# A fused recurrent block on one core: the head's operations reordered, epsilon folded into the statistics

**Profiler page.** How to read it: one execution, slowest core, us unless ns; L and a number is a source line. 1 busy time by engine, 2 the same in 40 slices (tenths; PEclk the granted TensorE clock), 3 DMA queues, 4 the chain that set the end, 5 groups by cost and what they waited for, 6 DMA issues and landing times.

```text
span 663.2 us, 21916 instructions
## 1 busy us (share of the span) xinstructions
PE 527.3 (80%) x7164; PEld 405.1 (61%) x7164; DVE 539.7 (81%) x3176; ACT 485.3 (73%) x3655; POOL 300.9 (45%) x533
## 2 busy tenths in 40 slices
PE   4677788888888888888888888888888888888673
PEld 2565666666666666666666666566666666666552
DVE  6556888888888888888888888888888888887777
ACT  3677777777777777877777777777777777777741
POOL 2433444544444455444444544444554444544332
PEclk9999999999999999955555555555555555555555
DMA  7000000000000000000000000000000000000000
GB/s 197 14 2 6 11 2 11 9 10 10 11 5 7 11 10 9 11 9 6 7 9 11 10 10 10 7 6 11 9 10 10 11 3 9 10 10 9 10 2 12
DMA packets 15319, 8.94 MB, mean 13 GB/s; under 512 B 1314, under 2 KB 15076, under 8 KB 15204
## 3 DMA queue, kind: packets, MB, share of 16 engines
q1 hardware_dynamic: 15204, 7.54, 4.0%
HBM read 3.48 MB, written 2.10 MB: 8 GB/s over the span
## 4 chain that ended last, share of the span: by engine, by line
PE 59%; ACT 32%; issue 4%; DVE 2%; POOL 1%; DMA 1%; POOLq 0%; SPq 0%; DVEq 0%; ACTq 0%
PE U L1068 15%; PE ZP L1072 13%; ACT guess L449 10%; PE DN L1068 9%; PE Z L1068 7%; ACT HF L438 7%; ACT h_near L439 6%; PE TA L1068 5%; PE TA L1169 5%; PE Z L1072 3%; PE DN L1169 2%; PE ZP L1068 1%; ACT post_a_hi L454 1%; ACT xn_hi L454 1%; ACT pre_g L466 1%
## 5 line engine op out<-in xcount | busy, mean ns | idle before, releaser
L1068 PEld LDWEIGHTS Z<-guess,wh_parts 128*128 128x128 bf16 x3069 | 161.4, 105 | 214.6 <-issue 174.1
L449 ACT ACTIVATE guess<-ZP 128x4 f16<-128x4 f32 x1023 | 177.4, 173 | 133.4 <-PE ZP L1072 131.7
L1072 PE MATMUL ZP<-h_near,wh_low 128*128 128x4 f16 x1023 | 167.8, 164 | 108.8 <-ACT h_near L439 103.9
L551 DVE TENSOR_TENSOR h_lo<-HF,guess 128x4 f16<-128x4 f32 x1024 | 165.2, 161 | 100.5 <-ACT HF L438 80.1
L1068 PE MATMUL Z<-guess,wh_parts 128*128 128x4 f16 x3069 | 226.5, 167 | 0.0
L439 ACT ACTIVATE h_near<-Z 128x4 f16<-128x4 f32 x1024 | 172.8, 169 | 0.0
L1072 PE MATMUL Z<-h_lo,wh_low 128*128 128x4 f16 x1023 | 167.8, 164 | 0.0
L438 ACT ACTIVATE HF<-Z 128x4 f32<-128x4 f32 x1024 | 161.8, 158 | 0.0
L1095 PEld LDWEIGHTS <-wh_low 128*128 128x128 f16 x1023 | 141.3, 138 | 7.9
L1107 PEld LDWEIGHTS <-wh_low 128*128 128x128 f16 x1023 | 106.5, 104 | 0.0
L354 POOL TENSOR_TENSOR n_r<-n_mv,p_mhalf 128x1 f32<-128x1 f32 x64 | 35.3, 552 | 65.5 <-DVE n_mv L570 65.5
(11 more groups left out here) (276 smaller groups left out, 1333.6 us busy)
## 6 DMA issues: line engine op xcount, KB each, us to landing
result<-X SPq DMA_DIRECT2D x32, 64.0 KB, 1.5
emb_before<-emb SPq DMA_DIRECT2D x30, 62.0 KB
X<-x SPq DMA_DIRECT2D x3, 512.0 KB, 7.2
emb_before<-emb SPq DMA_DIRECT2D x30, 2.0 KB
X<-x SPq DMA_DIRECT2D x1, 448.0 KB, 4.0
w<-w_up_t SPq DMA_DIRECT2D x1, 256.0 KB, 3.4
w<-w_down_t SPq DMA_DIRECT2D x1, 256.0 KB, 3.7
wmats<-window_mats SPq DMA_DIRECT2D x1, 192.0 KB, 4.7
```

Of the source, the lines that this page charges most:

```text
L449: nc.scalar.activation(guess[par][:, cols], (Z[par] if first else ZP)[:, cols], ACT.Tanh).then_inc(guess_ready, 1)
L551: nc.vector.tensor_tensor(h_lo[par][:, cols], HF[:, cols], guess[par][:, cols], ALU.subtract).then_inc(hlo_ready, 1)
L1068: return nc.tensor.matmul(dst, stationary, moving, start=start, stop=stop, skip_group_check=True)
L1072: return nc.tensor.add_instruction(mybir.InstMatmult(name=nc.get_next_instruction_name(), start_tensor_calc=start, stop_tensor_calc=stop, ...
```

**Timings so far.**

| | before |
|---|---|
| median of three runs | 664.32 us |
| profiled execution, its own time | 664.97 us |
| its span in the trace | 663.2 us |
| TensorE busy | 527.3 us (80%) |
| VectorE busy | 539.7 us (81%) |
| ScalarE busy | 485.3 us (73%) |
| GpSimd busy | 300.9 us (45%) |
| chain that ended last, by engine | PE 59%, ACT 32%, issue 4%, DVE 2%, POOL 1%, DMA 1% |
| first step of the recurrence, its first tanh | 16.57 us |
| last tanh of a guess | 637.83 us |

**Reference program.**

```python
x = x + 0.5 * L0_ffn(ln(x), w_up, w_down)           # "pre": ternary weights, RMS norm, exact GELU
x = x + L0_attn(ln(x), Wi, bi, Wh, bh)               # h = tanh(xt + h @ Wh.T + bh), 1,024 steps
x = x + 0.5 * L0_ffn(ln(x), w_up, w_down)           # "post"
x = x + 0.5 * L1_ffn(ln(x), ...)                     # here 0.5 * (layernorm of ln(x)) * ln_g + 0.5 * ln_b
x = x + L1_attn(ln(x), guidance_trajectories)        # "traj": windows of 8 differences
x = x + 0.5 * L1_ffn(ln(x), ...)                     # "last"
```

```python
alpha = mean(abs(w));  w_t = sign(w) * (abs(w) > 0.5 * alpha)
x_norm = x / (sqrt(mean(x * x)) + 1e-8);  y = x_norm @ w_t.T
```

**Modification.** The identity matrix is no longer loaded; GpSimd writes it. `b_i` and `b_h` are loaded ahead of `w_down`. The ternary `w_down` is made from its sign and absolute value, in two halves, as `w_up` was. The up products take the high parts of two blocks and then their low parts. In the first tile the squares go to a bank of their own (`Z[1]`), each half before its low parts' end, and the remaining down products stand behind them. The splitting of the recurrent weights moves from slots 10, 18, 22 to slots 18, 21, 22. Each row of statistics gets a third triple that holds epsilon, so that the aggregation gives the variance with epsilon; the addition is gone, and where both variances are needed ("pre", "post") a second aggregation stands in its place. A factor 1/sqrt(1+1e-5) goes into `half_g`.

```diff
+            nc.gpsimd.memset(id32[:], 1.0).then_inc(S["ident"], 1)
+            pool.wait_ge(S["ident"], 1)
+            nc.gpsimd.affine_select(id32[:], id32[:], [[-1, P]], ALU.is_equal, 0.0, base=0,
+                                    channel_multiplier=1).then_inc(S["ident"], 1)
...
-            def stats(dst, src, made):
-                nc.vector.bn_stats(dst, src).then_inc(S[made], 1)
+            def stats(bn, src, made):
+                nc.vector.bn_stats(bn[:, 0:6], src).then_inc(S[made], 1)
...
-            def add_eps(mv, need, made, n):
-
+            def aggr_pair(f, made, part, n):
+
+                after(dve, made[:-2] + "bn", n)
+                nc.vector.bn_aggr(f["mv"][:, part, :], f["bn"][:, 0:9 if part else 6]).then_inc(S[made], 1)
...
                     if k == 9:
+                        thresholds(1)
+                        down_weights(0)
                         g_low("pre", 1, 0)
                     if k == 10:
                         g_low("pre", 1, 1)
+                        down_weights(1)
+                    if k == 18:
                         split_high()
                         split_rest(0)
-                    if k == 18:
+                    if k == 21:
                         dve.wait_ge(S["in_x1"], 16)
-                        stats(fp["bn"][:], tile_of(1), "prebn")
+                        stats(fp["bn"], tile_of(1), "prebn")
                         split_rest(1)
                     if k == 22:
-                        add_eps(ln_mv, "lnmv", "lnve", 1)
-                        aggr(fp["mv"][:, 0:2], fp["bn"][:], "prebn", "premv", 2)
+                        aggr_pair(fp, "premv", 0, 2)
                         split_rest(2)
-                        add_eps(fp["mv"], "premv", "preve", 2)
+                        aggr_pair(fp, "premv", 1, 2)
...
-            def down_weights():
-
-                dve.wait_ge(S["thr"], 3)
-                nc.vector.tensor_scalar(wtmp[:, 1, :], w32[:, 1, :], thr[:, 3:4], None, ALU.is_lt).then_inc(S["below"], 1)
-                dve.wait_ge(S["below"], 1)
-                nc.vector.scalar_tensor_tensor(down_w[:], w32[:, 1, :], thr[:, 1:2], wtmp[:, 1, :], ALU.is_gt,
-                                               ALU.subtract).then_inc(S["tern"], 1)
+            def down_weights(half):
+
+                dve.wait_ge(S["sign"], 2)
+                dve.wait_ge(S["thr"], 2)
+                c = slice(half * FF // 2, half * FF // 2 + FF // 2)
+                nc.vector.scalar_tensor_tensor(down_w[:, c], wtmp[:, 1, c], thr[:, 1:2], wsign[:, 1, c], ALU.is_gt,
+                                               ALU.mult).then_inc(S["tern"], 1)
...
+            nc.vector.memset(stat[:, :, 6:8], 0.0).then_inc(S["eps"], 1)
+            nc.vector.memset(stat[:, 0:4, 8:9], D * LN_EPS).then_inc(S["eps"], 1)
+            nc.vector.memset(stat[:, 4:7, 8:9], D * LN_EPS * LN_EPS / (1.0 + LN_EPS)).then_inc(S["eps"], 1)
+            dve.wait_ge(S["eps"], 3)
...
             def up(s, n, i):
 
-                b, part = i // 2, i % 2
+                half, part, second = i // 4, i // 2 % 2, i % 2
+                b = 2 * half + second
                 if s == "post" and i == 4:
                     after(pe, "preg1", min(n + 2, TILES))
-                if i == 0:
-                    after(pe, s + "a_lo", n)
+                if i in (0, 2):
+                    after(pe, s + ("a_lo" if part else "a_hi"), n)
...
+                after(pe, s + "ghi", 1)
+                products(0, 0, "gram")
+                if s == "post":
+                    products(0, 0, "down")
+                after(pe, s + "ghi", 2)
+                products(1, 0, "gram")
+                if s == "post":
+                    products(1, 0, "down")
+                else:
+                    pe.wait_ge(S["tern"], 3)
+                    products(0, 0, "down")
+                after(pe, s + "glo0", n)
+                products(0, 1, "gram")
+                products(0, 1, "down")
+                after(pe, s + "glo1", n)
+                if s == "post":
+                    products(1, 1, "down")
+                products(1, 1, "gram").then_inc(S[s + "gram"], 1)
                 if s == "pre":
-                    pe.wait_ge(S["tern"], 3)
...
+                    pe.wait_ge(S["tern"], 4)
+                    products(1, 0, "down")
+                    products(1, 1, "down").then_inc(S["down"], 1)
```

More of the change, by code:

```diff
@@ L82, in build @@
         wtmp = sb("wtmp", [P, 2, FF])
-        wsign = sb("wsign", [P, FF])
+        wsign = sb("wsign", [P, 2, FF])
         absum = sb("absum", [P, 2])
         warm = sb("warm", [P, 1])
-        thr = sb("thr", [P, 4])
+        thr = sb("thr", [P, 2])
         rw32 = sb("rw32", [P, 2, P])
@@ L107, in build @@
         F = {}
-        for s in ("pre", "post"):
+        stat = sb("stat", [P, 7, 9])
+        for i, s in enumerate(("pre", "post")):
             F[s] = dict(
-                bn=sb(s + "_bn", [P, 6]), mv=sb(s + "_mv", [P, 3]), sd=sb(s + "_sd", [P, 2]),
+                bn=stat[:, i, :], mv=sb(s + "_mv", [P, 2, 2]), sd=sb(s + "_sd", [P, 2]),
                 den=sb(s + "_den", [P, 1]), scale=sb(s + "_scale", [P, 1]), xs=sb(s + "_xs", [P, D]),
@@ L161, in build @@
         for s in ("pre", "post"):
-            for n in ("bn", "mv", "ve", "sd", "den", "scale", "xs", "xsT", "a_hi", "a_lo", "up0", "up1", "g0", "g1",
+            for n in ("bn", "mv", "sd", "den", "scale", "xs", "xsT", "a_hi", "a_lo", "up0", "up1", "g0", "g1",
                       "ghi", "glo0", "glo1", "gram", "ss", "rms", "rden", "rs", "y"):
                 S[s + n] = sem(s + "_" + n)
-        for n in ("lnbn", "lnmv", "lnve", "lnr", "xn", "xnT", "xnhi", "xnlo", "hT", "x2",
-                  "n1bn", "n1mv", "n1ve", "n1r", "n1t", "n1xb", "x4", "ebn", "emv", "eve", "er", "emb",
+        for n in ("lnbn", "lnmv", "lnr", "xn", "xnT", "xnhi", "xnlo", "hT", "x2",
+                  "n1bn", "n1mv", "n1r", "n1t", "n1xb", "x4", "ebn", "emv", "er", "emb",
                   "shift", "diff", "mag2", "mag", "magc", "irec", "imag", "mw", "c1", "unit", "unitT",
                   "uhi", "ulo", "dots", "th", "omt", "rec0", "rec1", "ex", "exhi", "exlo", "infl", "rsum", "c2",
-                  "vn", "v", "vhi", "vlo", "win", "wden", "wrec", "wscale", "x5", "n2bn", "n2mv", "n2ve", "n2r",
+                  "vn", "v", "vhi", "vlo", "win", "wden", "wrec", "wscale", "x5", "n2bn", "n2mv", "n2r", "eps",
                   "n2t", "n2xb", "x6",
                   "z", "h", "near", "zp", "guess", "hlo", "xi", "xi16", "stored",
-                  "in_x0", "in_x1", "in_x", "in_up", "in_down", "in_id", "in_mask", "in_r", "in_b1", "in_b", "in_g", "in_i16", "in_c", "in_ln",
-                  "split", "stepT", "stepTs", "exT", "abs", "sign", "abs_down", "vgate", "shifts", "ghi", "glo", "wcol", "thr_sum", "thr", "tern", "below", "gprep", "gps", "gpe", "ones",
+                  "in_x0", "in_x1", "in_x", "in_up", "in_down", "ident", "in_mask", "in_r", "in_b1", "in_b", "in_g", "in_i16", "in_c", "in_ln",
+                  "split", "stepT", "stepTs", "exT", "abs", "sign", "abs_down", "down", "vgate", "shifts", "ghi", "glo", "wcol", "thr_sum", "thr", "tern", "gprep", "gps", "gpe", "ones",
                   "pconst", "bsplit", "biased", "ones16", "lnready", "pads"):
@@ L231, in down_bank, with gram_bank @@
             return Z[1] if isinstance(n, int) and n == TILES else U[0]
+        def gram_bank(s, n):
+            return Z[1] if s == "pre" and n == 1 else down_bank(s, n)
         def step_of(r):
@@ L359, in fill @@
                 if r < 0 and k == 23:
-                    root(F["pre"]["sd"][:], F["pre"]["mv"][:, 1:3], p_half[:], "preve", "presd", 2)
+                    root(F["pre"]["sd"][:], F["pre"]["mv"][:, :, 1], p_half[:], "premv", "presd", 4)
                 if r == 0 and k == 3:
-                    root(F["pre"]["sd"][:], F["pre"]["mv"][:, 1:3], p_half[:], "preve", "presd", 3)
+                    root(F["pre"]["sd"][:], F["pre"]["mv"][:, :, 1], p_half[:], "premv", "presd", 6)
                 if r >= 0 and k == 21 and r + 3 < TILES:
-                    root(F["pre"]["sd"][:], F["pre"]["mv"][:, 1:3], p_half[:], "preve", "presd", r + 4)
+                    root(F["pre"]["sd"][:], F["pre"]["mv"][:, :, 1], p_half[:], "premv", "presd", 2 * r + 8)
                 if k == 1 and r < 0:
-                    root(F["pre"]["sd"][:], F["pre"]["mv"][:, 1:3], p_half[:], "preve", "presd", n_pre)
+                    root(F["pre"]["sd"][:], F["pre"]["mv"][:, :, 1], p_half[:], "premv", "presd", 2 * n_pre)
                 if k == 3 and first:
-                    root(F["post"]["sd"][:], F["post"]["mv"][:, 1:3], p_half[:], "postve", "postsd", n_a)
+                    root(F["post"]["sd"][:], F["post"]["mv"][:, :, 1], p_half[:], "postmv", "postsd", 2 * n_a)
                 if k == 4 and traj:
-                    root(e_r[:], e_mv[:, 2:3], p_mhalf[:], "eve", "er", n_b)
```

(112 more changed lines are left out.)

56 lines of the change are left out of this document (24 added, 32 removed).

**Effect.** Run time stayed within half a per cent, down by 0.14%.

The kernel takes 663.43 us (663.12 to 663.65, 22 runs) against 664.35 us (664.21 to 664.64, 22 runs): 0.92 us less, ratio 0.9986, 95% interval 0.998 to 0.9991.

What follows compares the result with a forecast made beforehand. Between head and tail the kernel was taken as bound by its recurrence, so the loop gains nothing; 0.4 us from the head and 0.9 us from the tail sum to 1.3 us, giving 663.0 us, range 662.2 to 663.8.

Steps and rivals of the forecast that it cites:

- the more likely side of the line of 0.2%: Whole kernel: faster by over 0.2%, chance 0.52, against 0.43 for within 0.2% and 0.05 for slower by over 0.2%.
- head term of 0.4: Head, before the first step: earlier squares, less what moved operations take back, plus the missing epsilon, net 0.4 us gained.
- tail term of 0.9: Tail, after the last step: epsilon waits removed, plus 0.1 us from the pair of aggregations, 0.9 us gained in all.
- The loop gives nothing: Loop: VectorE idles 100.5 us ahead of the step's subtraction, so epsilon operations leaving it count for nothing.
- The danger named: Loop: second aggregation, about 0.03 us longer, delays the subtraction 64 times; loop loses 2 us, kernel takes about 665.0 us.
- some four waits of 0.21 us in series: Tail: each epsilon cost one dependent operation, 0.21 us; some four such waits in series, three whole and one in part.
- The squares were to open 0.8 us earlier: Head: with up products in two passes, the squares' last products and sum follow near 10.1, 0.8 us earlier.
- The six operations that split the recurrent weights: Head: now behind the squares, they outlast the root, so the denominator moves only about 0.5 us, to 11.5.
- The next tile's statistics and two casts: Head: now ahead of the layernorm's statistics, they take back 0.3 us.
- The missing epsilon: Head: the missing epsilon gives 0.2 us.

Runs made afterwards that it cites:

- the new head alone: The kernel after with the third triple taken back and the statistics of the kernel before; measured 664.37 us, ratio 1.0 against before.

**Why the prediction was right in direction and range, and wrong in one term.**

**The forecast.** It was 663.0 us, faster by 1.3 us, in a range of 662.2 to 663.8. Measured were 663.43 us, faster by 0.92 (ratio 0.9986, interval 0.998 to 0.9991). Direction and range held; the more likely side of the line of 0.2% did not. The forecast was a head term of 0.4 and a tail term of 0.9; the traces show about -0.1 and 1.0. The range was wide enough to hold that miss, so that it held says nothing for the head's term.

**The main cause.** Most of the gain is the epsilon that no longer stands as an operation of its own between an aggregation and its power. With epsilon as a third triple of the statistics, and nothing else of the change, the old kernel took 663.79 us, 0.58 us of the 0.92, and its median span fell from 662.6 to 661.6 us; the full change has 661.7. All the rest of the change without the triple left the time at 664.37 us, exactly that of the kernel before. The remaining 0.34 us of the time came only with both together; it lies outside the span, and its cause is not shown.

**The loop gives nothing: right.** It was said that VectorE idles ahead of each step's subtraction, so that fewer operations there give nothing. From the first to the last guess the loop took 621.26 us before and 621.24 after, while VectorE's idle time ahead of the subtraction grew from 100.5 to 112.6 us. The danger named, that the wider second aggregation delays each step and costs 2 us, did not come.

**The tail gives 0.9 us: right in mechanism, its size partly by luck.** It was put down to epsilon alone, mostly to some four waits of 0.21 us in series. The tail went from 25.37 to 24.37 us. With the triple alone it was 24.62, so epsilon gave 0.75. A wait gave 0.18 us and not 0.21: the power stands 0.27 us behind the aggregation instead of 0.45, as the wider aggregation takes 0.20 us instead of 0.18. The remainder came with the last tile's up products in two passes and its squares in the new order, which the forecast had counted only in the head (0.12 to 0.18 us with all but the triple). This gain, not counted, made up for epsilon's shortfall.

**The head gives 0.4 us net: this step failed.** The two traces seem to bear it out: the first guess, the end of the head, comes at 16.57 before and at 16.09 after. But in the trace of before `w_up` landed late: its absolute value began at 4.60, in the other seven traces at 3.78 to 4.23, and that execution took 664.97 us where the median is 664.35. Less those 0.6 us, before's first guess stands at 15.97 (an estimate: 16.57 less 0.6; in the old kernel with only the new order of loads the trace has it at 15.96). So the head became 0.1 us longer where 0.4 shorter was forecast. The late load itself is not in the forecast, which added up differences. Step by step, against the trace of the old head with the triple alone, whose `w_up` came in time:

- The squares were to open 0.8 us earlier. They open at 9.91 against 10.22, 0.3 us: here most of the miss lies. The change issues `w_down` behind the bias loads, so its absolute value waits for the load until 5.72 instead of following at 5.07, and the cast that the first up product needs stands behind it on ScalarE (at 6.34 instead of 5.68). With `w_down` issued first again the squares opened at 9.53, 0.7 us earlier than in the old head, and the kernel took 663.14 us, 1.2 us less than before. So the new products were worth nearly what was forecast; the delay by the load was not in the forecast at all.
- The six operations that split the recurrent weights, now behind the squares, were to take 0.3 us of that gain back and leave 0.5. They took 0.4 and left nothing: the denominator of the RMS norm stands at 11.39, in the old head at 11.32. GpSimd's root beside them, which the denominator needs, took 0.93 us instead of 0.55 and ended at 11.36, with the last split (11.35).
- The next tile's statistics and two casts ahead of the layernorm's statistics were to cost 0.3 us. That was right: from the tile's output `x` to the aggregation 1.05 us (11.78 to 12.83) against 0.72 (11.70 to 12.42).
- The missing epsilon was to give 0.2 us ahead of the layernorm's power. Right: the power follows the aggregation by 0.27 us (12.83 to 13.10), in the kernel before by 0.45 (13.11 to 13.56).

That these moved operations take back what the new products gain was shown by moving them alone: with the splits in VectorE's gaps ahead of the squares, and the next tile's statistics and casts back beside the root, all else as in the change, the root took 0.55 us, the denominator came 0.38 us earlier (11.01), the aggregation followed `x` by 0.72 us again, the first guess came at 15.36 instead of 16.09, and the kernel took 662.65 us, 0.78 less than the change as made.

**A longer root.** The root took 0.93 us beside VectorE operations that include subtractions with two inputs in SBUF, in the three traces that have these there, and 0.55 beside statistics and casts. The Trainium skill, SBUF — State Buffer, section "Who interferes with whom", says that a VectorE instruction with two inputs in SBUF contends with a GpSimd instruction that reads SBUF. The traces agree only in part: in the change's own trace the layernorm's power took 0.56 us (from 13.10) beside two such subtractions (12.99 to 13.45). Which of the six operations held the root was not isolated.

**What stays open.** The time lies 1.72 to 1.80 us above the span in six of the eight kernels, and 2.14 and 2.05 us in the two that have the triple without the rebuilt weights and products. So in time the triple alone gave 0.58 us, the rest of the change alone 0.00, both together 0.92, while the spans add up (1.0, 0.0 and 0.9). No row shows where those 0.35 us are spent.

**What to carry to other kernels.**

Before a sum is built on a trace, or two traces are compared, compare the profiled execution's own time with the median: here 0.6 us of excess sat in one load of the head, and made a head that had become 0.1 us longer look 0.5 us shorter. When loads change their order, ask which work waits for the one that now comes later: two small loads ahead of `w_down` cost 0.29 us. When work is moved, ask what stands behind it in the queue at the new place: here the splits behind the squares, with the next tile's statistics and casts behind `x`, cost 0.78 us more than the splits in the gaps and the statistics beside the root. A dependent operation of one column between aggregation and power cost 0.18 us in the serial chains of head and tail (0.45 us to the power, without it 0.27), and nothing in the loop, which waits elsewhere.

**What the runs showed of the hardware that was not expected.**

- Two loads of 512 bytes issued ahead of a load of 256 KB held it back: with them first, the absolute value of `w_down` began at 5.53 to 5.95 in five programs, with `w_down` first, and `w_up` in time, at 5.07 and 5.09.
- One column's root on GpSimd took 0.93 us beside the six splitting operations of VectorE, and 0.55 us beside a statistics operation and two casts.
- The mean granted clock of TensorE differed much between the profiled executions (0.515 of full speed with the new head alone, 0.919 with `w_down` first), and the loop did not notice: 621.27 us (16.14 to 637.41) and 621.24 us (15.71 to 636.95). The tail did where it rose: with the splits in the gaps it was 1.00 for two microseconds of the last tile's products, where the change's own trace has 0.50, and the tail took 24.2 us instead of 24.4.
